# Own slot by a predicated copy, one spread product for both slots, and constant products on PE in the first stages

## The diff under test

ACT copies only the first slot's columns of a bank to `own`; DVE then writes the second slot's columns over them where `selT` of the second slot is not zero (`moe_pick`). `spread_rows` holds both slots' ones, so that four products for each sequence spread the weights instead of eight, to one bank instead of two. DVE multiplies 512 columns straight to `a_sum`, and `moe_asum` is gone. `warm(at, n)` issues n products of the identity's bits, read as 128 x 256 16-bit numbers, into a bank that is written anew afterwards; 82 of them stand between the first stages. The orders of PE, POOL, ACT and DVE are laid anew, and POOL makes the identity ahead of the late constants.

```diff
+            def warm(at, n):
+                pe.wait_ge(*free_at[at])
+                for k in range(n):
+                    mm(bank[at][:, 0:2 * P], ident[:].bitcast(BF16)[:, 0:P], ident[:].bitcast(BF16), start=True, stop=True)

             def moe_spread(b, at):
                 pe.wait_ge(s["rw_s"], b + 1)
-                ps = take_pair(at, (s["a_s"], b + 1))
-                home["e", b] = at
+                ps = take("e", b, at, (s["a_s"], b + 1))
                 for g in range(G):
-                    for slot in range(2):
-                        to = (g % 2) * 2 * P + slot * P
-                        last = mm(ps[:, g // 2, to:to + P], spread_rows[:, 4 * slot + g].rearrange("p h d -> p (h d)"),
-                                  w_rec[:], start=True, stop=True)
+                    last = mm(ps[:, g * P:(g + 1) * P], spread_rows[:, g].rearrange("p h d -> p (h d)"), w_rec[:],
+                              start=True, stop=True)

-            def moe_asum(b):
-                pool.wait_ge(s["a_s"], b + 1)
-                if b >= 1:
-                    pool.wait_ge(s["y_ps"], b)
-                pool.tensor_tensor(a_sum[:], a_sb[:, :, 0, :], a_sb[:, :, 1, :], ALU.add).then_inc(s["asum_s"], 1)

     # ACT, moe_values
-                copy(pv_sb[:, 2 * gp:2 * gp + 2].rearrange("p g t -> p (g t)"), bank[home["pv", (b, gp)]]).then_inc(s["pv_s"], 1)
+                copy(own[:, 2 * gp:2 * gp + 2, :], bank[home["pv", (b, gp)]].rearrange("p (g w t) -> p g w t", g=2, w=2)[:, :, 0, :]
+                     ).then_inc(s["pv_s"], 1)

+            def moe_pick(b, gp):
+                dve.wait_ge(s["pv_s"], 2 * b + gp + 1)
+                dve.copy_predicated(own[:, 2 * gp:2 * gp + 2, :], selT[:, b, 1, :].bitcast(U16).unsqueeze(1).to_broadcast([P, 2, P]),
+                                    bank[home["pv", (b, gp)]].rearrange("p (g w t) -> p g w t", g=2, w=2)[:, :, 1, :]
+                                    ).then_inc(s["own_s"], 1)

             def moe_attended(b):
                 dve.wait_ge(s["e_ps"], b + 1)
-                dve.wait_ge(s["pv_s"], 2 * b + 2)
+                dve.wait_ge(s["own_s"], 2 * b + 2)
                 if b >= 1:
-                    dve.wait_ge(s["asum_s"], b)
-                dve.tensor_tensor(a_sb[:].rearrange("p g w t -> p (g w t)"), pair_row[home["e", b]],
-                                  pv_sb[:].rearrange("p g t -> p (g t)"), ALU.mult).then_inc(s["a_s"], 1)
+                    dve.wait_ge(s["y_ps"], b)
+                dve.tensor_tensor(a_sum[:].rearrange("p g t -> p (g t)"), bank[home["e", b]],
+                                  own[:].rearrange("p g t -> p (g t)"), ALU.mult).then_inc(s["a_s"], 1)

     # the head of PE's order
-            front_cT(0, 6); setup_cos(6); front_n1T(0, 7); front_ft(0, 6); front_fv(0, 7); front_dots(0, 6)
-            front_nrm(0, 7); front_cT(1, 4); setup_bv(7); front_ft(1, 4); front_rt(0, 6); front_n1T(1, 7)
+            warm(6, 8); front_cT(0, 6); warm(6, 7); setup_cos(6); front_ft(0, 6); front_n1T(0, 7); warm(6, 1)
+            front_fv(0, 6); warm(6, 3); front_dots(0, 6); front_nrm(0, 7); front_cT(1, 4); setup_bv(5); warm(7, 4)
...
+            front_cT(2, 5); warm(0, 6); moe_max(0, 0, 0, 1); warm(0, 17); moe_max(0, 1, 0, 1); warm(6, 6)
+            front_ft(2, 6); warm(5, 4); front_n2T(1, 5); moe_mv(0, 2); front_logits(1, 6); moe_q(1, 5); moe_k(1, 6)
```

More of the change, by code:

```diff
@@ L8 @@
 I32 = mybir.dt.int32
+U16 = mybir.dt.uint16
 ALU = mybir.AluOpType
@@ L102, in mixed_layers_kernel @@
         comb, mv = sb("comb", [P, 2, 2, G, E, HD], BF16), sb("mv", [P, 2, 2, P], BF16)
-        p_sb, pv_sb = sb("p_sb", [P, 4, 2, 2, 2 * P]), sb("pv_sb", [P, G, 2 * P])
+        p_sb, own = sb("p_sb", [P, 4, 2, 2, 2 * P]), sb("own", [P, G, P])
         rec, w_rec = sb("rec", [P, P]), sb("w_rec", [P, P])
-        a_sb, a_sum = sb("a_sb", [P, G, 2, P]), sb("a_sum", [P, G, P])
+        a_sum = sb("a_sum", [P, G, P])
         n3, n3T, qx, qx_bf = sb("n3", [P, D]), sb("n3T", [P, P]), sb("qx", [P, P]), sb("qx_bf", [P, P], BF16)
@@ L376, in moe_values @@
                 pe.wait_ge(s["exp_s"], 4 * b + 2 * gp + 2)
-                ps = take("pv", (b, gp), at, (s["pv_s"], 2 * b + gp + 1))
+                ps = take("pv", (b, gp), at, (s["own_s"], 2 * b + gp + 1))
                 for gi in range(2):
@@ L411, in moe_out @@
                 pe.wait_ge(s["wrows_s"], FRONT_OF[b] + 1)
-                pe.wait_ge(s["asum_s"], b + 1)
+                pe.wait_ge(s["a_s"], b + 1)
                 ps = take("y", b, at, (s["x2_s"], b + 1))
@@ L526, in _ @@
[L526 to L530, removed]
@@ new lines, in _ @@
+            front_fv(0, 6); warm(6, 3); front_dots(0, 6); front_nrm(0, 7); front_cT(1, 4); setup_bv(5); warm(7, 4)
+            front_ft(1, 7); front_rt(0, 6); warm(6, 10); front_n1T(1, 6); warm(6, 3); front_fv(1, 6); warm(6, 4)
+            front_dots(1, 6); warm(6, 7); front_n2T(0, 6); warm(7, 2); front_nrm(1, 7); front_logits(0, 6)
+            moe_k(0, 4); moe_q(0, 6); front_rt(1, 7); moe_v(0, 4); setup_out_bias(6); front_rows(0, 5)
+            front_wrows(0, 2); cross_kv(0, 4); front_sel(0, 5); front_wsel(0, 2); cross_kv(1, 4); setup_ffn(0, 7)
@@ new lines, in _ @@
+            front_cT(2, 5); warm(0, 6); moe_max(0, 0, 0, 1); warm(0, 17); moe_max(0, 1, 0, 1); warm(6, 6)
+            front_ft(2, 6); warm(5, 4); front_n2T(1, 5); moe_mv(0, 2); front_logits(1, 6); moe_q(1, 5); moe_k(1, 6)
+            front_n1T(2, 5); moe_scores(0, 0, 0, 1); front_rows(1, 6); front_fv(2, 4); moe_q(2, 5); front_dots(2, 4)
+            front_sel(1, 6); moe_scores(0, 1, 0, 1); front_nrm(2, 6); moe_values(0, 0, 4); moe_max(1, 0, 0, 1)
+            moe_k(2, 6); front_sel(2, 7); moe_values(0, 1, 4); front_wrows(1, 6); moe_max(1, 1, 0, 1)
@@ new lines, in _ @@
+            front_rt(2, 7); moe_v(1, 6); moe_q(3, 4); front_sel(3, 6); front_wsel(1, 7); moe_v(2, 4); moe_mv(1, 6)
+            moe_max(2, 0, 0, 1); moe_sums(0, 7); setup_ffn(1, 6); moe_scores(1, 0, 0, 2); moe_max(2, 1, 1, 3)
+            moe_spread(0, 0); setup_ffn(2, 2); front_n2T(2, 3); moe_mv(2, 6); moe_scores(1, 1, 0, 2)
+            front_logits(2, 6); moe_values(1, 0, 7); moe_k(3, 6); moe_sums(1, 4); front_rows(2, 6)
+            moe_scores(2, 0, 0, 1); moe_values(1, 1, 6); moe_v(3, 7); moe_max(3, 0, 0, 2); moe_q(4, 2)
@@ new lines, in _ @@
+            moe_values(2, 0, 6); moe_scores(2, 1, 0, 1); moe_k(4, 7); moe_out(0, 4); moe_spread(1, 7)
+            moe_sums(2, 4); moe_max(3, 1, 0, 1); front_sel(4, 6); cross_n3T(0, 7); moe_values(2, 1, 5)
+            cross_q(0, 6); moe_out(1, 7); moe_max(4, 0, 0, 1); moe_mv(3, 6); moe_spread(2, 7)
+            moe_scores(3, 0, 0, 2); moe_q(5, 6); cross_n3T(1, 7); cross_max(0, 0, 1); cross_q(1, 7)
+            front_wrows(2, 6); moe_scores(3, 1, 0, 2); moe_max(4, 1, 1, 3); moe_values(3, 0, 0)
@@ new lines, in _ @@
+            cross_scores(0, 1, 2); moe_sums(3, 6); moe_mv(4, 7); cross_shifts(0, 0); moe_k(5, 1)
+            cross_shifted(0, 0); cross_shifted(0, 1); moe_values(3, 1, 7); moe_out(2, 6); moe_scores(4, 0, 0, 1)
+            cross_values(0, 6); cross_max(1, 0, 2); front_wsel(2, 7); front_sel(5, 2); cross_out(0, 6)
+            moe_spread(3, 3); moe_v(4, 7); moe_max(5, 0, 0, 2); cross_shifts(1, 2); cross_kv(2, 7); moe_q(6, 2)
+            moe_values(4, 0, 7); moe_scores(4, 1, 0, 1); cross_scores(1, 2, 3); cross_n3T(2, 0); moe_k(6, 1)
@@ new lines, in _ @@
+            cross_shifted(1, 0); moe_sums(4, 2); moe_max(5, 1, 0, 2); cross_shifted(1, 1); cross_q(2, 3)
+            front_sel(6, 0); cross_values(1, 6); moe_mv(5, 7); cross_max(2, 0, 2); moe_out(3, 3)
+            moe_values(4, 1, 7); moe_max(6, 0, 0, 2); cross_shifts(2, 2); cross_kv(3, 3); moe_v(5, 7)
+            moe_scores(5, 0, 0, 1); cross_n3T(3, 7); front_sel(7, 4); moe_q(7, 5); cross_out(1, 6); moe_v(6, 0)
+            cross_scores(2, 1, 3); moe_scores(5, 1, 0, 2); cross_shifted(2, 0); cross_q(3, 0); cross_shifted(2, 1)
@@ new lines, in _ @@
+            moe_values(5, 0, 1); moe_max(6, 1, 1, 2); moe_k(7, 0); cross_values(2, 6); moe_mv(6, 7)
+            cross_max(3, 1, 2); cross_kv(4, 0); tail_n4T(0, 7); cross_out(2, 6); moe_spread(4, 7); moe_sums(5, 2)
+            moe_out(4, 7); moe_scores(6, 0, 0, 2); cross_scores(3, 1, 3); moe_values(5, 1, 0); cross_shifts(3, 1)
+            cross_n3T(4, 4); cross_shifted(3, 0); cross_shifted(3, 1); moe_max(7, 0, 0, 2); tail_gate(0, 1)
+            cross_values(3, 6); moe_scores(6, 1, 0, 2); cross_out(3, 6); cross_q(4, 7); moe_spread(5, 2)
@@ new lines, in _ @@
+            moe_max(7, 1, 0, 3); moe_values(6, 0, 3); moe_sums(6, 4); moe_out(5, 5); moe_values(6, 1, 6)
+            cross_max(4, 0, 1); moe_mv(7, 7); tail_n4T(1, 4); cross_kv(5, 5); moe_v(7, 7); cross_scores(4, 0, 2)
+            cross_shifts(4, 7); moe_spread(6, 6); tail_gate(1, 1); cross_shifted(4, 0); cross_shifted(4, 1)
+            cross_n3T(5, 6); moe_out(6, 7); moe_scores(7, 0, 0, 1); cross_q(5, 6); cross_values(4, 7)
```

(108 more changed lines are left out.)

140 lines of the change are left out of this document (6 added, 134 removed).

## The program it belongs to

```
x = x + cosine_similarity(layernorm(x), ctx)            # 128 x 128 per sequence
# layer 2: for each expert e, over the tokens that are members of e
q, k, v = xg @ w{q,k,v}[e] + b{q,k,v}[e]                # 16 heads of 8
att = softmax(where(valid, q @ k.T * 0.5, -1e9))
y = (att @ v) @ wo[e] + bo[e]
out[token] += prob[token, e] * y                        # two experts per token
x = x + out
x = x + cross_attention(layernorm(x), ctx)              # 16 heads of 8
x = x + fp4_ffn(layernorm(x))                           # gate and up 352 wide, down
```

## Baseline

| | |
|---|---|
| median of three runs | 280.01 us (279.73 to 280.26) |
| the profiled execution | 279.5 us, span 277.6 us |
| PE busy | 228.5 us, 82% |
| DVE busy | 189.9 us, 68% |
| ACT busy | 150.1 us, 54% |
| POOL busy | 153.0 us, 55% |
| mean granted clock of PE | 0.954 |
| the chain that ended last | PE 53%, DVE 19%, issue 10%, POOL 8%, ACT 7% |

### Profiler output for the unedited kernel

The page is one execution under the profiler, slowest core; times in us unless marked ns, Lnnn a source line. Parts: engine busy times, 40 slices in busy tenths (PEclk is TensorE's granted clock), DMA queues, the critical chain, the costliest instruction groups (busy, mean ns, idle before and its releaser), DMA issues.

```text
span 277.6 us, 7763 instructions
## 1 busy us (share of the span) xinstructions
PE 228.5 (82%) x2973; PEld 165.4 (60%) x2985; DVE 189.9 (68%) x400; ACT 150.1 (54%) x380; POOL 153.0 (55%) x220
## 2 busy tenths in 40 slices
PE   0658977898989998899899998898998988768353
PEld 0426845667766876756767767565566765544222
DVE  3982846133575375825885869989897699998971
ACT  3842398463576864567548565673735635243110
POOL 8266496478159308197039369475567367454521
PEclk9999999798899999999999999999999999968975
DMA  5402200000000000000000000000000000000000
GB/s 141 134 24 57 64 2 1 2 0 2 2 2 4 0 2 4 2 2 0 2 2 4 5 0 2 4 2 1 2 12 1 2 2 12 9 13 0 9 19 9
DMA packets 7890, 3.90 MB, mean 14 GB/s; under 512 B 2230, under 2 KB 7856, under 8 KB 7856
## 3 DMA queue, kind: packets, MB, share of 16 engines
q1 hardware_dynamic: 6272, 2.63, 3.5%
q10 hardware_dynamic: 1584, 0.79, 1.0%
HBM read 2.89 MB, written 0.52 MB: 12 GB/s over the span
## 4 chain that ended last, share of the span: by engine, by line
PE 53%; DVE 19%; issue 10%; POOL 8%; ACT 7%; POOLq 0%; ACTq 0%; DVEq 0%
PE pair L303 6%; PE pair L366 5%; PE pair L392 5%; PE pair L404 5%; PE pair L380 4%; DVE shift_f L1353 3%; PE pair L458 2%; PE pair L416 2%; ACT p_sb L1002 2%; PE pair L480 2%; PE pair L328 2%; ACT px L1062 2%; POOL ln_rstd L628 2%; DVE pair L1365 2%; PE pair L243 2%
## 5 line engine op out<-in xcount | busy, mean ns | idle before, releaser
L1325 DVE TENSOR_REDUCE comb<-pair 128x8 bf16<-128x1024 f32 x32 | 37.8, 1225 | 25.8 <-PE pair L343 25.7
L1002 ACT ACTIVATE p_sb<-pair 128x1024 f32<-128x1024 f32 x32 | 31.5, 1020 | 10.7 <-PE pair L370 10.7
L710 POOL TENSOR_TENSOR q_bf<-q_sb,selT 128x512 bf16<-128x512 f32 x16 | 18.3, 1155 | 17.1 <-issue 8.6
L719 POOL TENSOR_TENSOR q_slot<-q_sb,selT 128x512 f32<-128x512 f32 x16 | 18.2, 1155 | 11.7 <-ACT selT L833 11.7
L1353 DVE TENSOR_REDUCE shift_f<-pair 128x8 f32<-128x1024 f32 x16 | 18.8, 1218 | 2.1 <-PE pair L444 2.1
L1062 ACT ACTIVATE px<-pair 128x1024 f32<-128x1024 f32 x16 | 16.2, 1023 | 6.8 <-PE pair L469 6.7
L1365 DVE TENSOR_SCALAR pair<-pair 128x1024 f32<-128x1024 f32 x16 | 19.3, 1225 | 0.5 <-PE pair L458 0.5
L366 PE MATMUL pair<-q_slot,k_sb 32*128 32x256 f32 x256 | 18.5, 401 | 1.3 <-issue 0.6
L380 PE MATMUL pair<-p_sb,v_sb 128*32 128x256 f32 x256 | 17.2, 384 | 0.7 <-ACT k_sb L833 0.4
L404 PE MATMUL pair<-w_rec,spread_rows 128*128 128x128 f32 x128 | 16.1, 279 | 0.9 <-ACT p_sb L1002 0.8
L392 PE MATMUL pair<-p_sb,den_rows 128*32 128x128 f32 x512 | 16.4, 283 | 0.0
(11 more groups left out here) (257 smaller groups left out, 611.8 us busy)
## 6 DMA issues: line engine op xcount, KB each, us to landing
out_dram<-result SPq DMA_DIRECT2D x8, 64.0 KB, 1.6
wq_load<-in_L_ffn_wq_dram ACTq DMA_DIRECT2D x1, 256.0 KB, 2.9
wk_load<-in_L_ffn_wk_dram ACTq DMA_DIRECT2D x1, 256.0 KB, 3.4
wv_sb<-in_L_ffn_wv_dram ACTq DMA_DIRECT2D x1, 256.0 KB, 4.1
wo_sb<-in_L_ffn_wo_dram SPq DMA_DIRECT2D x16, 16.0 KB
x_sb<-in_x_dram SPq DMA_DIRECT2D x1, 256.0 KB, 3.8
x_sb<-in_x_dram SPq DMA_DIRECT2D x1, 192.0 KB, 3.0
c_sb<-in_ctx_dram SPq DMA_DIRECT2D x1, 192.0 KB, 3.8
```

What stands on the lines that cost most here:

```text
L710: pool.tensor_tensor(q_bf[:, b % 2, slot], q_sb[:, b % 2], selT[:, b, slot, :].unsqueeze(1).to_broadcast([P, G, P]), ALU.mult).then_inc(s[ ...
L1002: act.activation(p_sb[:, 2 * gp + r].rearrange("p k a t -> p (k a t)"), pair_row[home["s", b, gp][r]], ACT.Exp).then_inc(s["exp_s"], 1)
L1325: dve.tensor_reduce(comb[:, b % 2, slot, 2 * r:2 * r + 2, :, 0].rearrange("p i g -> p (i g)"), pair[home["mx", b, slot][r]][:].rearrange(" ...
```

## Timing with the edit

The kernel now needs 3.7% less time.

The changed kernel took 269.59 us (median of four runs, 269.01 to 273.58) against 279.87 us for the kernel before: ratio 0.963, 95% interval 0.960 to 0.965. The forecast was 270.8 us. Some executions of a kernel run a few us longer than its others, and not always at a lower granted clock (273.58 us at 0.968, 269.01 at 0.961); the ratios leave out those over 1.5% above the fastest and the medians don't, so kernels are compared by ratio, or by traces.

The account below looks back on a forecast made before the run. PE was taken to bound 50 to 160 us, DVE to be nearly as full until 240 us and fullest after. Sum: 280.0 - 6.7 (spread) - 3 - 1 (constant products) + 1.5 (picks) = 270.8 us, range 264.5 to 277.5.

Parts of the forecast that it names:

- PE time in the middle counts, so the halved spread is worth 6.7 us: On PE, 64 instead of 128 spread records of 279 ns save 6.7 us, half of that line's 4.8% of the chain.
- POOL loses its addition; I count nothing for it: On POOL, the a_sum work goes; counted as no gain, since the chain seldom waits for POOL (8%).
- The constant products save 3 us early and 1 us of clock later: On PE, 82 products fill early idle time: 3 us saved between 15 and 36 us, 1 us of clock from 50 to 160.
- The constant products might cost 279 ns each and overrun PE's idle time: On early PE, 82 products take 22.9 us, 5 over the idle time; with late DVE waits about 284 us; slower had 0.10.
- Sixteen picks give back 1.5 us of DVE time: On DVE, picks add 6.7 us, the shorter multiplication saves 4.2; of net 2.5 us more, 1.5 is charged.
- The order as mere width: The new order of all queues was given no term in the sum, only the width of the range.

## Review

### Why the time was right, and which steps were not

The prediction said 270.8 us and faster; the chip said 269.6 us and faster. That the sum came so near is luck: the spread was counted 2.7 us too high and POOL's addition 2.5 us too low, which cancelled, and the sum left out a condition, the new order, without which nothing was gained.

**The main cause.** The shorter combining, in an order laid for it, lets DVE's work come earlier. Between 50 and 240 us DVE did 145.2 us of work where it had done 130.9, so 17.9 us were left after 240 us instead of 27.9, and the kernel ended 9.7 us sooner by span. It could because it waited less for PE: ahead of three kinds of operations, the reductions of the expert attention, the addition to x and the multiplication of the combining, 11.5 us in all instead of 43.9; with the picks' own waits and all others it idled 44.8 us between 50 and 240 us instead of 59.1. With the old order of the engines' queues kept and only the combining changed the ratio to the kernel before was 1.002; with the new order kept and the old combining put back it was 1.026; with both it was 0.963, and 0.977 in a second set of runs. As laid here, neither half gains alone; a better order for either half by itself was not tried.

**"PE time in the middle counts, so the halved spread is worth 6.7 us."** The work fell as read: 128 records of 279 ns (16.1 us busy, as records overlap) became 64 of 280 (8.8 us). The worth was mis-sized. In the new order, doing each spread product twice cost 4.0 us by trace, not 6.7; in the old order the 7.1 us that PE no longer worked between 50 and 240 us became 7.1 us more idle time of PE (21.4 against 14.3), and times did not fall. The step that failed is taking half of the line's share of the chain (4.8% of 277.6 us) as the gain. The chain names what was waited for last; when that shrinks, the queues still meet at the next wait, here DVE's 13.9 us for ACT at the picks, of which 6.9 lie in a gap where DVE had waited for PE before.

**"POOL loses its addition; I count nothing for it."** Wrong. POOL's addition stood between the multiplication and the projection of every sequence. A pass of 1.04 us put back there in the changed kernel, with each spread product already done twice, cost 2.5 us; together the two took the ratio from 0.963 to 0.994. The chain before gave POOL only 8%, and I read that as off the path, but what the pass holds up is the projection and all that follows on PE and DVE.

**"The constant products save 3 us early and 1 us of clock later."** The size was up to 2 us too high, the place wrong. Before 36 us nothing was saved: the first router products came at 28.05 us before, at 28.61 after, and at 27.20 with the products left out, so there they cost 1.4 us. The first scores came at 49.86 us before and 50.33 after. What they buy lies between: without them the granted clock was 0.83 at 40 to 44 us and 0.50 up to 52 us, after stretches in which PE was busy 1.39 to 2.33 of 4 us; with them it was 1.00 from 36 to 52 us (the kernel before had 0.84 and 0.73 from 48 to 56), and the scores that came at 50.3 us came at 53.0 without. Net worth 2.7 us there and 3.3 at the end by these two executions, about 2 by the spans of the other three without the products. The Trainium skill (TensorE: Matmul & The Clock Gate, section on the HAM clock gate) says that the throttled state is the default and that activity releases it, with 1.2 and 2.4 GHz as the two levels; the trace agrees, with 0.50 after the thin stretches and 1.00 where the products filled them.

**"The constant products might cost 279 ns each and overrun PE's idle time."** This was named as the strongest way to a slower kernel, and its price was misread. 279 ns is how long one spread record lasts, and records overlap: 128 of them took 16.1 us of PE. The 82 products took 14.9 us, not 22.9, and the picks' waits for ACT came to 6.9 us in all.

**"Sixteen picks give back 1.5 us of DVE time."** Size of the operation right (440 ns against 0.42 us), its worth too high: with each pick done twice, 7.1 us of added work cost about 0.9 us in the traced execution once its early lead is taken off, and two others span 1.1 to 1.5 us more than the changed kernel. DVE looks nearly full late, but the picks come where it waits for ACT anyway (6.9 us ahead of the picks).

**The order as mere width.** I put the new order into the range and not into the sum. It is a precondition, as far as was tried: the old order, with the picks placed by hand, turned the whole saving into waits.

**What adds up.** Spread 4.0, POOL pass 2.5 and constant products 2 to 3.3, less 0.9 for the picks, make 7.6 to 8.9 of the 9.7 us by span. That this comes near is no proof: the parts are read from single executions, each in the new order against the rest of the change, and in the old order the combining alone gave nothing. What stays open: what ACT's shorter copies (386 ns for 597) are worth, how the further 9.1 us that the whole old combining took in the new order (283.4 us, against 274.3 with the pass and the doubled spread) divide between its second bank, its wider passes and the places of its additions, and how far better places for the picks would have helped in the old order.

### What to carry to other kernels

Ask of a saving not only how much of the chain its line holds, but which engine has work left at the end and whether that work can come earlier; here the end was 240 us, plus what DVE had left, plus 9 to 12 us, in six kernels from 267.9 to 283.4 us. A small pass of a half-idle engine between two steps of each sequence can be a link of the path where the chain gives that engine only 8%, and the way to price it is to put it back alone. When several in-order queues are laid by hand, change the order along with the work and test each without the other before giving either the credit.

### What was unexpected of the hardware

The constant products do not raise the clock at the same moment in every execution. In one execution of the changed kernel the twelve products of the norms took 1.50 us at 27.2 us:

```profile
27.18 1.50 PE L250 MATMUL pair<-ones,vt_sq 64*128 64x1 f32 x12
```

and in another of the same kernel 2.72 us, as long as without the constant products:

```profile
29.91 2.72 PE L250 MATMUL pair<-ones,vt_sq 64*128 64x1 f32 x12
```

The second was not behind the first up to 22 us; it was 2.7 us behind at these products, 3.9 by the router products that follow, and stayed 4.4 to 5.3 us behind to the end. The Trainium skill (TensorE: Matmul & The Clock Gate, section on the HAM clock gate) says that the number of products that run ahead of the rise is run-variable; here the two executions differ by about half of what the change gained, so a kernel's early products can't be judged from one execution.

In the second execution the granted-clock column read 1.00 from 24 to 32 us although the twelve products took 2.72 us there; in the first it read 1.00 from 24 to 28 us, where they took 1.50 us, and 0.61 from 28 to 32. Ahead of the first change that the column shows, in these two traces, the durations tell the level and the column doesn't.
